# Second expert stage: split weights loaded from memory instead of computed again

**Profiler page.** The page is one execution under the profiler, slowest core; times in us unless marked ns, Lnnn a source line. Parts: engine busy times, 40 slices in busy tenths (PEclk is TensorE's granted clock), DMA queues, the critical chain, the costliest instruction groups (busy, mean ns, idle before and its releaser), DMA issues. The chain is left out here.

```text
span 2330.6 us, 49506 instructions
## 1 busy us (share of the span) xinstructions
PE 2107.9 (90%) x15981; PEld 985.0 (42%) x15981; DVE 1818.3 (78%) x5652; ACT 1288.5 (55%) x2656; POOL 782.9 (34%) x830
## 2 busy tenths in 40 slices
PE   4599899939899997999999999999999956999998
PEld 4588557714344442233333333333333323444443
DVE  6699346558798886788888888888888827888886
ACT  6655245313233342688888888888888742333332
POOL 3444112113333444233333333333333112333343
PEclk8799999969999998899999999999999977999999
DMA  7000000040000000111111111111111110000000
GB/s 224 1 0 0 1 1 1 1 144 1 1 1 2 1 1 28 48 48 48 44 48 48 48 46 47 47 46 45 46 47 46 39 39 10 18 27 18 27 18 28
DMA packets 87299, 77.71 MB, mean 33 GB/s; under 512 B 32574, under 2 KB 77470, under 8 KB 86446
## 3 DMA queue, kind: packets, MB, share of 16 engines
q1 hardware_dynamic: 87094, 75.13, 10.7%
HBM read 49.34 MB, written 25.73 MB: 32 GB/s over the span
## 5 line engine op out<-in xcount | busy, mean ns | idle before, releaser
L1581 DVE CUSTOM_DVE_ANT_0 b_biased<-b_s_ps,b_bias_tab 128x512 bf16<-128x512 f32 x1024 | 665.5, 687 | 122.5 <-PE b_s_ps L1688 114.1
L1529 ACT ACTIVATE b_probsT<-b_t_ps,b_s_unscale 128x512 f32<-128x512 f32 x1024 | 646.8, 685 | 185.9 <-PE b_t_ps L1708 182.8
L1990 ACT ACTIVATE part_f<-experts__f,gscaled_f 128x256 f32<-128x256 f32 x512 | 214.1, 469 | 430.9 <-PE experts__f L2247 423.5
L2247 PE MATMUL experts__f<-w_hi_f,xT_hi_f 128*128 128x512 f16 x1024 | 393.3, 384 | 5.8 <-DVE acc_f L2107 5.8
L2247 PE MATMUL experts__f<-w_lo_f,xT_hi_f 128*128 128x512 f16 x1024 | 391.7, 382 | 0.0
L2247 PE MATMUL experts__f<-w_hi_f,xT_lo_f 128*128 128x512 f16 x1024 | 391.2, 382 | 0.0
L1943 POOL TENSOR_TENSOR pair_f<-part_f 128x512 f32<-128x512 f32 x128 | 167.1, 1305 | 443.5 <-ACT part_f L1990 436.6
L1727 PE MATMUL b_o_ps<-b_probsT,b_v_sb 128*32 128x512 f32 x2048 | 273.6, 606 | 0.8 <-ACT b_probsT L1529 0.4
L2107 DVE SCALAR_TENSOR_TENSOR acc_f<-experts__f,gscaled_f,acc_f 128x256 f32<-128x256 f32 x384 | 185.8, 484 | 69.3 <-PE experts__f L2247 53.8
L1688 PE MATMUL b_s_ps<-b_stacks 48*128 48x512 f16 x1024 | 203.7, 395 | 21.6 <-DVE b_q_max L1581 12.8
L1701 PE MATMUL b_t_ps<-b_stacks 52*128 52x512 f16 x1024 | 196.7, 381 | 5.3 <-ACT b_probsT L1529 3.5
(11 more groups left out here) (269 smaller groups left out, 3577.4 us busy)
## 6 DMA issues: line engine op xcount, KB each, us to landing
b_stacks<-b_q_parts SPq DMA_DIRECT2D x384, 32.0 KB, 1.8
b_stacks<-b_k_parts SPq DMA_DIRECT2D x384, 32.0 KB, 1.8
xres<-in_x_dram SPq DMA_DIRECT2D x16, 512.0 KB, 4.3
b_q_parts<-b_parts SPq DMA_DIRECT2D x32, 256.0 KB, 2.0
b_k_parts<-b_parts SPq DMA_DIRECT2D x32, 256.0 KB, 2.0
out_dram<-xres SPq DMA_DIRECT2D x16, 512.0 KB, 2.9
b_bias_tab<-b_ext SPq DMA_DIRECT2D x1, 4352.0 KB, 12.8
b_stacks<-in_few_dram SPq DMA_DIRECT2D x1, 2048.0 KB
```

The source lines that it names most:

```text
L1529: act.activation(probsT[:, kt, 2 * hp + e, :], bank(t_ps, e, t)[:, :], ACT.Exp, scale=s_unscale[:, 0:1]).then_inc(exp_done, 1)
L1581: dve.tensor_tensor_reduce(out=biased[:, t % 2, e, :], in0=bank(s_ps, e, t)[:, :], in1=bias_tab[:, window * S:(window + 1) * S], scale=1.0 ...
L1990: act.activation(part[:, j % 2, e - 4, :], main[n][:, h * D:(h + 1) * D], ACT.Copy, scale=gscaled[:, par, j, e:e + 1]).then_inc(scalar_fre ...
L2247: ins = pe.matmul(main[n][:, :], xs[:, par, j, k, :], ws[:, k, n * 512:(n + 1) * 512], start=(m == 0), stop=(m == 3 * KD - 1))
```

**Starting point.**

| | before |
|---|---|
| median of 3 runs | 2331.63 us (2330.95 to 2331.65) |
| the profiled execution's own time | 2332.36 us |
| its span in the trace | 2330.6 us |
| PE busy | 2107.9 us (90%) |
| VectorE busy | 1818.3 us (78%) |
| ScalarE busy | 1288.5 us (55%) |
| GpSimd busy | 782.9 us (34%) |
| mean granted TensorE clock | 0.957 |

**Reference program.**

```python
def _L0_ffn_ref(x, gate_w, gate_b, expert_w, expert_b):
    B, S, D, O, E, K = (4, 512, 256, 256, 8, 2)
    logits = jnp.einsum('bsd,ed->bse', x, gate_w) + gate_b
    topv, topi = jax.lax.top_k(logits, K)
    keep = jax.nn.one_hot(topi, E, dtype=jnp.float32).sum(axis=-2)
    logits = jnp.where(keep > 0, logits, -jnp.inf)
    gate_score = jax.nn.softmax(logits, axis=-1)
    expert_out = jnp.einsum('bsd,edo->bseo', x, expert_w) + expert_b
    return jnp.einsum('bseo,bse->bso', expert_out, gate_score)

x = x + _L0_attn_a_ref(_layernorm(x, axis=-1), ...)
x = x + _L0_ffn_ref(_layernorm(x, axis=-1), gate_w, gate_b, expert_w, expert_b)
x = x + _L0_attn_b_ref(_layernorm(x, axis=-1), ...)
x = x + _L0_ffn_ref(_layernorm(x, axis=-1), gate_w, gate_b, expert_w, expert_b)
```

**Change tried.** The first expert stage stores w_hi and w_lo to memory, 1 MB each. When VectorE has read the position attention's bias table for the last time, SyncE loads them into that table's place, and the second expert stage takes them from there; it no longer loads, reduces, scales or splits anything of the weights. The small results (split gate weights, split biases, scales, constants) stay on chip between the stages. The second stage's VectorE order is new, too: the statistics of the second group now come ahead of the first group's gates. Two tiles of the position attention move into the place of a spent weight tile, which makes room.

```diff
-        oT_hi = sb("oT_hi", [P, KD, S], F16)
-        oT_lo = sb("oT_lo", [P, KD, S], F16)
+        spent = C.w_in_sb[:, :, :].rearrange("p k e -> p (k e)")
+        oT_hi, oT_lo = [spent[:, n * S:(n + 1) * S].bitcast(F16).rearrange("p (k q) -> p k q", k=KD) for n in range(2)]
...
                 read_max(B - 1, 3)
+                sp.wait_ge(max_done, B * SLOTS * 2)
+                C.keep.load(sp)
...
+def expert_keep(nc, C, ctx):
...
+    K.dram = nc.dram_tensor("f_w_parts", [2, P, KD, E * D], F16, kind="Internal").ap()
...
+    half = KD * E * D // 2
+    K.w_again = [C.bias_tab[:, n * half:(n + 1) * half].bitcast(F16).rearrange("p (k e) -> p k e", k=KD) for n in range(2)]
...
+    def store(sp, w_hi, w_lo):
+        for n, w in enumerate((w_hi, w_lo)):
+            sp.dma_start(K.dram[n], w[:, :, :]).then_inc(K.w_stored, 16)
+
+    def load(sp):
+        sp.wait_ge(K.w_stored, 32)
+        for n in range(2):
+            sp.dma_start(K.w_again[n], K.dram[n]).then_inc(K.w_in, 16)
...
+        again = ahead is None
+        if again:
+            w_hi, w_lo = K.w_again
...
                     load_ahead(sp)
-                if ahead is not None:
+                    sp.wait_ge(w_ready, 5)
+                    K.store(sp, w_hi, w_lo)
                     ahead.sync(sp, w_ready)
+                    sp.wait_ge(K.w_stored, 32)
...
-                pool.wait_ge(const_ready, 4)
+                pool.wait_ge(const_ready, 1 if again else 4)
                 rstd_of(0)
-                pool.wait_ge(wmax_ready, 3)
-                pool.partition_all_reduce(wmax_all[:, :], wmax[:, :], P, RMAX).then_inc(wmax_all_ready, 1)
+                if not again:
+                    pool.wait_ge(wmax_ready, 3)
+                    pool.partition_all_reduce(wmax_all[:, :], wmax[:, :], P, RMAX).then_inc(wmax_all_ready, 1)
                 rstd_of(1)
...
+                if again:
+                    split_lo(0, 0)
+                    row_stats(1)
+                    gates_before_exp(0)
+                    gates_after_exp(0, 0)
+                    layernorm(1)
+                else:
+                    scale_weights()
+                    split_lo(0, 0)
+                    weights_lo(0)
+                    split_biases()
+                    gates_before_exp(0)
+                    weights_lo(1)
+                    gates_after_exp(0, 0)
+                    weights_lo(2)
+                    weights_lo(3)
+                    row_stats(1)
+                    layernorm(1)
...
                 turn(0)
-                pe.wait_ge(w_ready, 1)
+                if not again:
+                    pe.wait_ge(w_ready, 1)
                 gate_logits(0, 0)
-                pe.wait_ge(eb_step, 6)
+                if again:
+                    pe.wait_ge(K.w_in, 32)
+                else:
+                    pe.wait_ge(eb_step, 6)
```

More of the change, by code:

```diff
@@ L1770, in _, with sb @@
                 all_batches(pe, slot)
+def expert_keep(nc, C, ctx):
+    D, E, TG = C.D, C.E, C.TG
+    KD = D // P
+    def sb(name, shape, dt=F32):
+        return ctx.enter_context(nc.sbuf_tensor(f"f_{name}", shape, dt))
+    K = C.keep = Shared()
+    K.dram = nc.dram_tensor("f_w_parts", [2, P, KD, E * D], F16, kind="Internal").ap()
+    K.gw_hi = sb("gw_hi", [P, KD, E], F16)
+    K.gw_lo = sb("gw_lo", [P, KD, E], F16)
+    K.gate_b = sb("gate_b", [P, TG, E])
+    K.eb_parts = sb("eb_parts", [P, D], F16)
+    K.unscale = sb("unscale", [P, 3])
+    K.iota8 = sb("iota8", [P, TG, E])
+    K.eye = sb("eye", [P, P], F16)
+    K.mhalf = sb("mhalf", [P, TG])
+    half = KD * E * D // 2
+    K.w_again = [C.bias_tab[:, n * half:(n + 1) * half].bitcast(F16).rearrange("p (k e) -> p k e", k=KD) for n in range(2)]
+    K.w_stored = ctx.enter_context(nc.semaphore("f_w_stored"))
+    K.w_in = ctx.enter_context(nc.semaphore("f_w_in"))
+    def store(sp, w_hi, w_lo):
[5 more added lines that the diff above has]
+            sp.dma_start(K.w_again[n], K.dram[n]).then_inc(K.w_in, 16)
+    K.store, K.load = store, load
 def token_ffn(nc, C, which, out_dram, load_ahead=None, ahead=None):
@@ L1795, in token_ffn @@
         gT_ps = small_ps[:, 128:256]
-        if ahead is None:
-            w32 = sb("w32", [P, KD, E, D])[:, :, :, :]
+        K = C.keep
+        gw_hi, gw_lo, gate_b, eb_parts, unscale = K.gw_hi, K.gw_lo, K.gate_b, K.eb_parts, K.unscale
+        iota8, eye, mhalf = K.iota8, K.eye, K.mhalf
+        again = ahead is None
+        if again:
+            w_hi, w_lo = K.w_again
         else:
@@ L1801, in token_ffn @@
                 "p (k e o) -> p k e o", k=KD, e=E)
[L1802 to L1819, removed]
+            w_hi = sb("w_hi", [P, KD, E * D], F16)
+            w_lo = sb("w_lo", [P, KD, E * D], F16)
+            gw32 = sb("gw32", [P, KD, E])
+            eb_rows = sb("eb_rows", [P, D])
+            eb_hi = sb("eb_hi", [P, D], F16)
+            eb_lo = sb("eb_lo", [P, D], F16)
+            is_lo = sb("is_lo", [P, 1])
+            is_hi = sb("is_hi", [P, 1])
+            wmax = sb("wmax", [P, 3])
+            wmax_all = sb("wmax_all", [P, 3])
+            scale = sb("scale", [P, 3])
         stats = sb("stats", [P, TG, 6])
@@ L1823, in token_ffn @@
         rstd = sb("rstd", [P, TG])
-        mhalf = sb("mhalf", [P, TG])
         xn = sb("xn", [P, TG, D])
@@ L1902, in _ @@
             def _(sp):
[L1903 to L1912, removed]
+                if not again:
+                    sp.dma_start(w32[:, :, :, :], C.expert_w.rearrange("(k p) e o -> p k e o", p=P)).then_inc(w_loaded, 16)
+                    sp.dma_start(gw32[:, :, :], C.gate_wT.rearrange("(k p) e -> p k e", p=P)).then_inc(w_loaded, 16)
+                    sp.dma_start(gate_b[:, :, :], C.gate_b.rearrange("(a b e) -> a b e", a=1, b=1)
+                                 .broadcast_to([P, TG, E])).then_inc(w_loaded, 16)
+                    sp.wait_ge(zeroed, 1)
+                    for j in range(TG):
+                        for c in range(3):
+                            at = 32 * j + E * c
+                            sp.dma_start(eb_rows[at:at + E, :], C.expert_b).then_inc(w_loaded, 16)
                     load_ahead(sp)
-                if ahead is not None:
+                    sp.wait_ge(w_ready, 5)
+                    K.store(sp, w_hi, w_lo)
                     ahead.sync(sp, w_ready)
+                    sp.wait_ge(K.w_stored, 32)
                 if out_dram is not None:
@@ L1924, in _ @@
             def _(pool):
-                pool.memset(eb_rows[:, :], 0.0).then_inc(zeroed, 1)
+                if not again:
+                    pool.memset(eb_rows[:, :], 0.0).then_inc(zeroed, 1)
                 pool.memset(gate_parts[:, :, :, :], 0.0).then_inc(const_ready, 1)
[L1927 to L1930, removed]
+                if not again:
+                    pool.tensor_copy(eye[:, :], ident[:, :]).then_inc(const_ready, 1)
+                    pool.memset(mhalf[:, :], -0.5).then_inc(const_ready, 1)
+                    pool.iota(iota8[:, :, :], pattern=[[0, TG], [1, E]], base=0, channel_multiplier=0,
+                              allow_small_or_imprecise_dtypes=True).then_inc(const_ready, 1)
                 def rstd_of(G):
@@ L1996, in _ @@
                 split_hi(0, 0)
[L1998 to L2002, removed]
+                if not again:
+                    act.wait_ge(prep_step, 4)
+                    for n in ORDER:
+                        act.activation(w_hi[:, :, n * 512:(n + 1) * 512],
+                                       w32[:, :, 2 * n:2 * n + 2, :].rearrange("p k e o -> p k (e o)"), ACT.Copy,
+                                       scale=scale[:, 0:1]).then_inc(w_hi_ready, 1)
                 exp_gates(0)
@@ L2027, in _ @@
                 dve.sem_inc(tile_done, 4)
-                dve.wait_ge(const_ready, 4)
+                dve.wait_ge(const_ready, 1 if again else 4)
                 def row_stats(G):
@@ L2125, in _ @@
                 layernorm(0)
[L2127 to L2155, removed]
@@ L2156, in _, with scale_weights @@
-                split_lo(0, 0)
+                def scale_weights():
+                    dve.wait_ge(w_loaded, 16 * (3 + 3 * TG))
+                    dve.tensor_reduce(wmax[:, 0:1], w32[:, :, :, :], AX.XYZ, ALU.max,
+                                      apply_absolute_value=True).then_inc(wmax_ready, 1)
+                    dve.tensor_reduce(wmax[:, 1:2], gw32[:, :, :], AX.XY, ALU.max,
+                                      apply_absolute_value=True).then_inc(wmax_ready, 1)
+                    dve.tensor_reduce(wmax[:, 2:3], eb_rows[:, :], AX.X, ALU.max,
+                                      apply_absolute_value=True).then_inc(wmax_ready, 1)
+                    dve.tensor_reduce(is_lo[:, :], ident[:, :].rearrange("p (j c e) -> p j c e", j=TG, c=4)[:, :, 2, :], AX.XY,
+                                      ALU.add).then_inc(eb_step, 1)
+                    dve.wait_ge(eb_step, 1)
```

(35 more changed lines are left out.)

**Outcome.** Run time went down by 1.1%.

| | before | after |
|---|---|---|
| median | 2331.29 us (4 runs, 2328.84 to 2331.65) | 2306.34 us (4 runs, 2305.34 to 2307.16) |
| ratio, with 95% interval | | 0.9894 [0.9879, 0.9909] |
| span of the profiled execution | 2330.6 us | 2304.6 us |
| VectorE busy | 1818.3 us | 1804.1 us |
| PE busy | 2107.9 us | 2107.2 us |

What follows compares the result with a forecast made beforehand. The prediction took TensorE to bound the kernel once the second expert stage runs. An earlier second tile (23.8 us) and no half clock (1.0) sum to 24.8 us saved, giving 2306.8 us, range 2303.5 to 2311.5.

Steps and rivals of the forecast that it cites:

- The sum: Total saving in the second expert stage: 23.8 us from the earlier second tile plus 1.0 us of half clock, 24.8 us.
- First matmul: Start of the second expert stage: without the weights in the path, the first expert matmul starts near 1921 instead of 1937.18.
- the 0.6 that was forecast: Start of the second expert stage: two GpSimd operations no longer precede the statistics, idle 1.19 us; about 0.6 us saved.
- Second tile: Second expert stage: without the reduction its matmuls start near 1929.9 instead of 1953.68, 23.8 us earlier.
- Half clock: Between the second expert stage's two tiles: PE no longer falls to half clock, saving 3.66 - 2.70 = 1.0 us.
- The added traffic: Beside the path: 2 MB loaded from 1876 on, 31 us before use; the store runs beside the first stage's matmuls.
- One reading: Second expert stage before: GpSimd stands still 21.73 us after its reduction, 6.99 us of it in the chain; all leaves the path.

**Why the prediction was right.**

The prediction was 2306.8 us and the time 2306.34 us. The main cause is that the preparation of the weights had held back the first and then the second tile of the second expert stage, with TensorE idle: VectorE worked on the weights ahead of the first group's gates, and a reduction on GpSimd held up the second group's rows. Once the split weights are taken from memory, the second tile starts 21.86 us into the stage instead of 45.78, and these 23.92 us are nearly all of the 25.33 that the stage became shorter.

That the number came within 0.5 us is luck in part. The sum said 24.8 us and the stage gave 25.33; the 1.25 us just ahead of the stage, where the attention's last twelve matmuls ran at a granted clock of 1.00 instead of 0.50, were in no term of it; and the moment at which the stage starts moves by some 4 us from one profiled execution to the next.

Point by point:

- First matmul. The prediction put it near 1921, with the weight loads and VectorE's weight passes out of the path. It came at 1920.25. The stage had started 0.67 us earlier, so the forecast was right to 0.1 us. The statistics' idle time at the start of the stage went from 1.19 to 0.59 us, the 0.6 that was forecast, though four of GpSimd's five first operations are gone and not two, as the prediction has it.
- Second tile. It said near 1929.9, with TensorE going on without a pause after the first tile; it was 1929.09. With only the reduction taken out of the kernel before, and all loads and passes kept, the stage became 8.72 us shorter and the kernel took 2321.53 us instead of 2332.09 (the median of 12 further runs of the kernel before). So that share belongs to the reduction by experiment: 7.2 us of waiting and 1.4 behind the second tile.
- Half clock. It forecast that TensorE, not idle between the two tiles, would keep its full clock and save 1.0 us in the second tile. That half tile went from 3.66 to 2.59 us. Before, TensorE had done next to nothing from 1945.10 to 1951.20 and then ran at a granted 0.55 up to 1956.0, close to the half rate of 1.2 GHz; after, the granted clock is 1.00 in that half tile, 2.4 GHz.
- Behind the second tile 1.41 us were saved in all, 0.3 more than the half tile explains. Its place shows at the very end, where GpSimd's wait between its last two additions is 0.37 us before and 0.07 after. It is 0.07 too with the reduction replaced by a copy, and 0.37 with only the raw weights loaded early, so it goes with the pause between the two tiles; why, no run shows.
- The added traffic. It said that the load would lie beside the path. With the load moved to the start of the stage the kernel took 2305.07 us and the first matmul stayed 13.02 us into the stage: the 2 MB have landed before the rows and gates are done, even without a head start. The store in the first stage costs nothing that can be seen: the second expert stage started between 1903.96 and 1907.23 in three profiled kernels with it and between 1904.12 and 1907.90 in three without. A cost of a few us would not show in that.

One reading was wrong. The prediction said that GpSimd stands still for 21.73 us after its reduction and that the chain shows 6.99 of it. Here are the reduction and GpSimd's next instruction before, from the timeline, and then the chain of waits between them:

```profile
1926.41 0.39 POOL L1951 PARTITION_ALL_REDUCE wmax_all_f<-wmax_f  x1 [14.17 <-DVE wmax_f L2132]
1948.53 0.19 POOL L1934 TENSOR_SCALAR var_eps_f<-mv_f 128x4 f32<-128x4 f32 x1 [21.73 <-issue]
```

```profile
1940.89 0.39 DVE mv_f L2036 x4
...
1941.55 6.99 issue
```

VectorE's statistics of the second group came only at 1941.28, so most of those 21.73 us were an ordinary wait for them. With a reduction put back into the changed kernel, where the statistics are ready, GpSimd went on 6.79 us after it and the time did not change (2305.63 us). The standstill is some 7 us, and in the kernel before it began only when the statistics had come. The sum did not hang on this, since it rested on when TensorE would be free. Where the statistics are ready, as in the changed kernel, a forecast by it would have been three times too large.

How the 16.26 us up to the first matmul divide: with only the raw weights loaded early in the kernel before, it came 4.89 us earlier, so this is the wait for the transfer. The remaining 11.4 are, by subtraction, VectorE's passes over the weights with the steps between them, its wait for the small loads of gate weights and biases (2.90 us idle in that run) and the 0.6 us at the start, less what the second group's statistics add in their new place; none of these was removed alone. The early load did not pay off in full: 0.65 us were lost up to the second tile, by a longer standstill of GpSimd, and 0.94 behind it, where TensorE's clock stayed low longer. So the chain's longest piece, the 7.77 us of a bias load, was not the main cost: with the early load it is 3.79 us, VectorE's passes stand right behind it, and the time was 2325.51 us, a small part of the way (3.30 of the 25.33 us within the stage).

**What to carry to other kernels.**

When a stage repeats a preparation whose result an earlier stage had, look at which moment each engine is first free to do the real work, and count the difference to that moment, not the busy time that goes away: VectorE's busy time fell by 14.2 us and the kernel by 25. A load at the head of the chain need not be worth its length (here 3.30 us in the stage for a piece of 7.77); ask what stands right behind it. And an idle stretch with two causes (here a standstill and a wait for data) has to be split at the moment when the data came, by the chain of waits, before it is called a cost of either.

**What the runs showed of the hardware that was not expected.**

GpSimd shows nothing for about 6 us ahead of a reduction over partitions and for about 7 us behind it. It shows best at a reduction that the first expert stage runs for the position attention, here in the kernel before, where the profile finds nothing that GpSimd waited for:

```profile
605.45 0.39 POOL L1046 PARTITION_ALL_REDUCE b_top_all<-b_top  x1 [5.86 <-issue]
612.78 1.25 POOL L1943 TENSOR_TENSOR pair_f<-part_f 128x512 f32<-128x512 f32 x1 [6.94 <-issue]
```

What is due ahead of a reduction can pass during a wait: in the second expert stage before, the reduction came 0.1 us after VectorE's last maxima, GpSimd having been idle for 14.17 us. What is due behind it did not. In the kernel before, the chain gives 6.99 us, and with the raw weights loaded early 7.63, both counted from the moment when the next instruction's data were there, although the reduction had ended 14.7 us earlier; with a reduction put back into the changed kernel, where these data were ready, it was 6.79. So the second standstill was not worked off during the wait: it came when the next ordinary instruction was due. Whether it falls on the path depends on the slack at that moment. It cost 7 us in the kernel before and nothing where the reduction was put back into the changed kernel.

The Trainium skill, in "GPSIMD Engine Reference", section "2.1 Instruction dispatch", says that the first call to a freshly loaded kernel on this engine pays a code load of about 6 us which shows as no instruction in the profile; the 5.86 us ahead of the position attention's reduction agree with it in size. That the return to ordinary instructions costs as much again is read from the traces here (6.79 to 7.63 us); what the engine does in either stretch they don't show.
